# Six gather steps beside each dense block instead of four, with 76 dense blocks instead of 82

## What was changed

Six gather steps stand beside each dense block, and 76 blocks are dense, so there is room for 76 x 6 = 456 steps a round and 22 blocks go by gathers alone. The list of blocks is kept in sets of eight bytes of which six are used, so that VectorE can still read it as whole words; the memset of that list and the DMA that brings it grow with it. In rounds two and three a fetch of six is issued as three, a wait for the first half of the other buffer's dense block, and three. Tiles that hold one set (`msg`, `idx`, `hot_g`) grow with `G`.

```diff
-END = 82
-WITH = 41
+END = 76
+WITH = 38
...
-    G = 4
+    G, GW = 6, 8
...
-    STEPS = SPAD + ES * P
-    MORE = (SPAD - BESIDE) // (2 * G)
+    SETS = SPAD // G
+    STEPS = SETS * GW + ES * P
+    MORE = (SETS - 2 * GI) // 2
...
-            V.memset(steps[0:1, 0:G], 0).then_inc(s_zero, 1)
+            V.memset(steps[0:1, 0:GW + SETS * GW], 0).then_inc(s_zero, 1)
...
-                    bs = load_blocks((it * 2 + j + 1) * (G // 4), G)
+                    bs = load_blocks((it * 2 + j + 1) * (GW // 4), GW)
...
-                def g_fetch(it, j):
+                def g_fetch(it, j, spread=False):
                     pool.wait_ge(staged[r][j], it + 1)
                     pool.sem_inc(claimed, 1)
                     for k in range(G):
+                        if spread and k == G // 2:
+
+                            pool.wait_ge(a_used[1 - j][0], it + (1 + (r - 1) * ITERS + j))
+                            pool.sem_inc(claimed, 1)
                         s = j * G + k
                         pool.indirect_dma_start(msg[:, s, 0:3 * width_of[r]], None, y_tab[r], bass.IndirectOffsetOnAxis(
                             ap=idx[:, s:s + 1], axis=0)).then_inc(gathered[r][j], 16)
 
                 with pool.Fori(0, GI) as i:
                     for j in range(2):
-                        g_fetch(i, j)
+                        g_fetch(i, j, r > 0)
...
-            sp.dma_start(steps[:, G:G + STEPS], row(steps_dram)).then_inc(s_path_in, 16)
+            sp.dma_start(steps[:, GW:GW + SETS * GW].rearrange("a (s e) -> a s e", e=GW)[:, :, 0:G],
+                         row(steps_dram[0:SETS * G]).rearrange("a (s e) -> a s e", e=G)).then_inc(s_path_in, 16)
+            sp.dma_start(steps[:, GW + SETS * GW:GW + STEPS], row(steps_dram[SPAD:SPAD + ES * P])).then_inc(s_path_in, 16)
```

More of the change, by code:

```diff
@@ L146, in gnn_program @@
     assert UNION >= YW >= BLOCKS * D and G * F1 <= 512 and 0 < GI <= ITERS and all(b <= 2 * GI or b - n >= 2 * GI for n, b in ((r[1], r[0] + r[1]) for r in REG)) and B0 >= 0 and DB % 2 == 0 and WPB % HB == 0
-    assert all(n % 2 == 0 and s0 % P == 0 and sum(d) * WD // wd % RING == 0 for _, n, wd, ds, s0 in REG for d in ds) and HIS % 2 == 0 and SPAD >= T + BLOCKS - 1 + 2 * G
+    assert all(n % 2 == 0 and s0 % P == 0 and sum(d) * WD // wd % RING == 0 for _, n, wd, ds, s0 in REG for d in ds) and HIS % 2 == 0 and (SETS - SETS % 2) * G >= T + BLOCKS - 1
     ctx = ExitStack()
@@ L168, in gnn_program @@
         path_dram = nc.dram_tensor("path_dram", [PATH], I16).ap()
-        steps_dram = nc.dram_tensor("steps_dram", [STEPS], U8).ap()
+        steps_dram = nc.dram_tensor("steps_dram", [SPAD + ES * P], U8).ap()
         base_dram = nc.dram_tensor("base_dram", [ES * P], F32).ap()
@@ L182, in gnn_program @@
         path = sb("path", [1, PATH], I16)
-        steps = sb("steps", [1, G + STEPS], U8)
+        steps = sb("steps", [1, GW + STEPS], U8)
         base_e = sb("base_e", [P, ES * P])
@@ L560, in _ @@
             n_more = smallf[:, 15 * CG:15 * CG + 1]
-            step(V.tensor_scalar(n_more, ps[:, 6, 1:2], float(2 * G - 1 - BESIDE), 0.0, ALU.add, ALU.max))
+            step(V.tensor_scalar(n_more, ps[:, 6, 1:2], float(GW - 1 - BESIDE), 0.0, ALU.add, ALU.max))
             step(V.tensor_copy(gidx[:, 0, 0:1], n_more))
-            step(V.tensor_single_scalar(gidx[:, 0, 0:1], gidx[:, 0, 0:1], (2 * G).bit_length() - 1,
+            step(V.tensor_single_scalar(gidx[:, 0, 0:1], gidx[:, 0, 0:1], GW.bit_length() - 1,
                                         op=ALU.arith_shift_right))
             step(V.tensor_copy(n_more, gidx[:, 0, 0:1]))
+            step(V.tensor_scalar(n_more, n_more, float(MORE), None, ALU.min))
             step(V.tensor_scalar(upto[:, 0:TC], upto[:, 0:TC], tail, -float(MID_S), ALU.add, ALU.add))
@@ L672, in _ @@
             step(V.tensor_tensor(w_in[0:D, 1, :], w_in[0:D, 1, :], ident[0:D, 0:D], ALU.add))
-            dve.wait_ge(s_path_in, 48)
+            dve.wait_ge(s_path_in, 64)
             dve.wait_ge(s_zero, 3)
@@ L790, in _ @@
                                         if b0 < 2 * GI:
-                                            bs = load_blocks((it * 2 + j) * (G // 4), G)
+                                            bs = load_blocks((it * 2 + j) * (GW // 4), GW)
                                             dve.wait_ge(gsum[0][1 - j], it + (1 + j))
@@ L863, in _ @@
                 with dve.Fori(0, ESTEPS // EB) as i:
-                    bs = load_blocks(i * (EB // 4) + (SPAD + G - LAG) // 4, EB)
+                    bs = load_blocks(i * (EB // 4) + (SETS * GW + GW - LAG) // 4, EB)
                     for h in range(EB):
@@ L880, in _ @@
                         V.tensor_tensor(to, to, ps[:, b, 0:P], ALU.add).then_inc(e_add, 1)
-                last = load_blocks((SPAD + ESTEPS + G - LAG) // 4, LAG)
+                last = load_blocks((SETS * GW + ESTEPS + GW - LAG) // 4, LAG)
                 for k in range(LAG):
@@ L1464, in _ @@
                     sp.dma_start(dst_rows.bitcast(I32), dst.rearrange("(p c) -> p c", p=TP)).then_inc(s_lde, 16)
-                    sp.wait_ge(s_path_in, 48)
+                    sp.wait_ge(s_path_in, 64)
                     sp.wait_ge(s_pc, len(jobs))
```

## The program it belongs to

```python
def _L0_gnn_ref(x, src, dst, W_fc, b_fc, W_res, b_res):
    agg = jax.ops.segment_sum(x[src], dst, num_segments=n)
    deg = jax.ops.segment_sum(jnp.ones_like(dst, dtype=x.dtype), dst, num_segments=n)
    mean = agg / jnp.maximum(deg, 1.0)[:, None]
    h = jax.nn.relu(jnp.concatenate([x, mean], axis=-1) @ W_fc + b_fc)
    return h + x @ W_res + b_res

def _general_conv(x, edge_attr, src, dst, Wm, bm, We, be, Ws, bs):   # twice, relu between
    msg = x[src] @ Wm + bm + edge_attr @ We + be
    agg = jax.ops.segment_sum(msg, dst, num_segments=x.shape[0])
    return agg + x @ Ws + bs
...
x = _layernorm(x + _L0_gnn_ref(...));  x = _layernorm(x + _L1_gnn_ref(...))
```

## Where the time went without the edit

| what | value |
|---|---|
| time, median of 3 runs | 4080.16 us (4078.81 to 4080.87) |
| profiled execution: its own time, its span | 4078.47 us, 4076.6 us |
| busy over the span: PE, PEld, DVE, ACT, POOL | 83%, 76%, 56%, 43%, 38% |
| gather DMAs issued (L1207) | 984 = 3 x 328, mean 1119 ns busy on POOL |
| dense multiplications (L1051) | 8134 in round one, 16072 in rounds two and three |
| 1300 to 1590 us (round one, late blocks) | PE busy 289.29 of 290, DVE 244.67, ACT 271.82 |
| 3130 to 3200 us (round two) | PE busy 68.99 of 70, DMA share 0.99, 393 GB/s |
| chain that ended last | PE L1051 48%, PE L1074 12% |

### Its profile

The page is one execution under the profiler, slowest core; times in us unless marked ns, Lnnn a source line. Parts: engine busy times, 40 slices in busy tenths (PEclk is TensorE's granted clock), DMA queues, the critical chain, the costliest instruction groups (busy, mean ns, idle before and its releaser), DMA issues.

```text
span 4076.6 us, 116913 instructions
## 1 busy us (share of the span) xinstructions
PE 3390.8 (83%) x40362; PEld 3109.5 (76%) x40362; DVE 2293.9 (56%) x5097; ACT 1736.0 (43%) x2264; POOL 1539.2 (38%) x1915
## 2 busy tenths in 40 slices
PE   0127998889999999677777797999999979999994
PEld 0125888888888888566666686999999979999994
DVE  7357988888888888577777745222222232222224
ACT  0014567778999999577777733000000120000000
POOL 7602122223444444222222215444444454444441
PEclk9758999999999999899999978999999999999997
DMA  2470345555665666466666626999999789999994
GB/s 91 72 70 29 129 168 203 202 203 227 247 238 234 240 246 247 169 188 186 188 188 186 191 60 214 389 388 390 390 390 392 288 310 390 393 393 390 393 393 173
DMA packets 313488, 1006.55 MB, mean 247 GB/s; under 512 B 139166, under 2 KB 232357, under 8 KB 249890
## 3 DMA queue, kind: packets, MB, share of 16 engines
q1 hardware_dynamic: 278870, 950.82, 63.2%
q0 software_dynamic: 34560, 54.98, 4.8%
HBM read 719.77 MB, written 289.08 MB: 247 GB/s over the span
## 4 chain that ended last, share of the span: by engine, by line
PE 67%; DVE 11%; issue 9%; ACT 4%; POOL 3%; DVEq 3%; DMA 2%; ACTq 0%; SPq 0%; POOLq 0%
PE ps L1051 48%; PE ps L1074 12%; ACT union L1357 3%; DVE union L869 3%; DVE union L756 3%; PE ps L1121 2%; PE ps L1043 2%; DVE abuf L880 2%; DVEq L434 1%; PE ps L1011 1%; DVEq L880 1%; POOL union L1161 1%; ACT abuf L1339 1%; PE ps L965 1%; POOL abuf L1161 1%
## 5 line engine op out<-in xcount | busy, mean ns | idle before, releaser
L1207 POOL DMA_INDIRECT msg<-y_tab,idx x984 | 1101.3, 1119 | 1664.3 <-ACT idx L1318 1395.3
L1051 PE MATMUL ps<-union,abuf 128*128 128x192 bf16 x16072 | 1378.2, 246 | 47.2 <-DMA abuf<-a_dram 27.6
L1051 PEld LDWEIGHTS ps<-union,abuf 128*128 128x128 f16 x16072 | 1318.7, 98 | 74.5 <-issue 41.0
L1339 ACT ACTIVATE abuf<-ps 128x784 f16<-128x784 f32 x1312 | 1077.4, 824 | 251.4 <-PE ps L1074 220.5
L756 DVE TENSOR_TENSOR union<-lane,union 128x1568 f16<-128x1568 f16 (+3 forms) x1536 | 1007.7, 708 | 86.6 <-PE ps L1074 57.3
L1051 PE MATMUL ps<-early,abuf 128*128 128x195 bf16 x8134 | 921.0, 249 | 0.1
L1051 PEld LDWEIGHTS ps<-early,abuf 128*128 128x128 f16 x8134 | 731.4, 99 | 114.6 <-issue 0.2
L1074 PE MATMUL ps<-union 128*128 128x392 f16 (+2 forms) x4480 | 738.1, 290 | 82.4 <-DVE union L756 45.8
L1318 ACT ACTIVATE idx<-src_g 128x4 int32 (+1 forms) x246 | 49.7, 203 | 1399.4 <-PE ps L1043 1388.2
L1121 PE MATMUL ps<-union 128*64 128x128 f32 x7280 | 479.9, 278 | 171.9 <-ACT union L1357 158.5
L1121 PEld LDWEIGHTS ps<-union 128*64 128x64 f32 x7280 | 394.4, 137 | 257.6 <-DVE abuf L880 194.4
(11 more groups left out here) (226 smaller groups left out, 1298.2 us busy)
## 6 DMA issues: line engine op xcount, KB each, us to landing
abuf<-a_dram SPq DMA_DIRECT2D x328, 1568.0 KB
a_dram<-abuf SPq DMA_DIRECT2D x82, 3136.0 KB
union<-in_edge_attr_dram SPq DMA_DIRECT2D x728, 160.0 KB, 2.4
msg<-y_tab,idx POOLq DMA_INDIRECT x984, 7.0
y_tab<-union SPq DMA_DIRECT2D x28, 336.0 KB, 2.9
y_tab<-early SPq DMA_DIRECT2D x7, 682.5 KB, 10.0
abuf<-x_pad SPq DMA_DIRECT2D x7, 448.0 KB
abuf<-x_pad SPq DMA_DIRECT2D x14, 224.0 KB, 2.8
```

The source lines that it names most:

```text
L1051: last = nc.tensor.matmul(ps[:, bank, 0:3 * width_of[r]], abuf[:, buffer, hi * P:(hi + 1) * P], ycols[r][:, hi, :], start=hi == 0, stop=hi ...
L1207: pool.indirect_dma_start(msg[:, s, 0:3 * width_of[r]], None, y_tab[r], bass.IndirectOffsetOnAxis(ap=idx[:, s:s + 1], axis=0)).then_inc(ga ...
L1339: A.activation(abuf[:, j, :].rearrange("p (h w d) -> p w h d", w=WPB, d=WD) [:, w:w + 2, :, :], ps[:, w % 4:w % 4 + 2, 0:WIN].rearrange("p ...
```

## A guess before measuring

Blocks follow without a gap: TensorE paces round one, TensorE and the DMA engines both pace rounds two and three. From about 4080 us, -56 (round one), -56 (rounds two and three) and +2 (start) give 3970 us, range 3940 to 4010.

## Measured

The edit cost 2.4% of the run time.

The changed kernel takes 4175.73 us (median of 8 runs, 4172.22 to 4182.73) against 4078.51 us for the kernel before (8 runs): ratio 1.024, 95% interval 1.0229 to 1.0252. It is slower by 97 us.

What follows compares the result with a forecast made beforehand.

Steps and rivals of the forecast that it cites:

- round one, -56 us: Dense blocks of round one: six fewer save 85 us, more gather multiplication costs 21, early VectorE work some 8; -56 us.
- 0.27 was said: Late block of round one, set by TensorE: more gather multiplication lengthens it by 0.27 us, 21 us in all.
- 1.2 was said: VectorE in round one: two additions and a larger one-hot tile add about 1.2 us a block, just what its wait holds.
- rounds two and three, -28 us each: Dense blocks of rounds two and three: 82 taking 717 us become 76 taking 689 us, -28 us a round.
- I take 9.06 us: Period of one dense block in rounds two and three after the change, 8.74 us before; 76 blocks make 689 us.
- 0.27 us of matmuls on TensorE: Rounds two and three: TensorE, busy throughout, adds 0.27 us a block for the added gather steps.
- 0.40 us of time on the DMA engines: Rounds two and three: DMA engines, at 0.99, take two more gathers a block of 0.20 us each, 0.40 us.
- the six gathers need 7.6 us of GpSimd, within the period: GpSimd in rounds two and three: six gathers at 1.26 us need 7.6 us a block, less than the block's period.
- the wait for half a block is over before the first three are issued: GpSimd's fetches in rounds two and three: the half-block wait ends before its first three gathers are issued; no size given.
- The rival, 4119 us: Slower end: VectorE's 1.2 us on every round-one block (+91 against 64), later periods 9.5 us (+5 a round); slower: chance 0.04.

## Review

### Why the prediction was wrong

**The main cause.** When GpSimd issues gathers one behind the other, TensorE pauses between instructions that wait for nothing in the program. In rounds two and three a run of four gathers had cost 0.27 us of pauses in the kernel before; a run of six cost 3.33 us. With two of the six fetches per block left out in these rounds, and every multiplication kept, the pauses vanished (0.02 us a block), a block took 8.70 us in place of 10.56, and the kernel 3901.67 us in place of 4175.73.

**Right: round one, -56 us.** The six dense blocks fewer and the two gather steps more gave 1332.6 to 1270.4 us, -62 us. A late block grew by 0.20 us where 0.27 was said. VectorE's added work went into its wait (1.30 to 0.58 us); with the 0.20 us by which the block grew it came to about 0.92 us where 1.2 was said.

**Wrong: rounds two and three, -28 us each; they took 84 and 90 us more.** The step that failed is "I take 9.06 us": it priced the two gathers as 0.27 us of matmuls on TensorE and 0.40 us of time on the DMA engines, and put the pace between the two sums. Both terms held: a set of 18 gather matmuls took 0.73 us in place of 0.54, and 6.5% of 4188 us over 1368 gathers is again 0.20 us each. But the block took 10.56 us. With all the added multiplications kept and only four fetches issued a block it took 8.70 us, 0.03 less than before (0.19 us of matmuls had come in, and 0.23 us of pauses had gone); with only a third of the gathered bytes it took 10.74 us and with a quarter fewer dense bytes 10.40 us, so the DMA engines did not set it. Whether six fetches without pauses would have given the 9.06 us is not shown: every run with six fetches a block had 1.24 us of pauses or more. The price was on neither engine's bill. Of the 1.86 us between 8.70 and 10.56, 1.38 us are pauses. The granted clock, 0.93 to 0.97 in two stretches of round two and 1.00 there before, accounts, by an estimate, for much of the rest: at 0.95, their mean, 10.56 us lose 0.53. One dense block after such a pause:

```profile
2499.56 9.91 PE ps L1053 x98
...
2510.03 8.16 PE ps L1053 x98
```

The first, behind a set that had come apart, had some of its 98 matmuls at the lower of the two clock levels (1.2 GHz): from 2500.2 to 2503.6 us the granted clock was 0.50; the second, without a pause before it, took 8.16 us. This chain lists pieces in order of time: start, us, what.

**Wrong in part, and in what was made of it: that the six gathers need 7.6 us of GpSimd, within the period, and that the wait for half a block is over before the first three are issued.** The first is true. The second was true of a third of the sets: of 144 in rounds two and three (from 30 us after the start of each) 48 went out as six in a row, and in 95 the fourth fetch waited. And where the wait was over, this was the danger and not the comfort: those 48 sets cost 3.33 us each, 48 x 3.33 = 160 us. With the wait between the third and the fourth fetch taken out altogether, the kernel took 4439.71 us.

**The sign was in the trace before.** It shows TensorE's weight loads idle for "issue" 44 times in 600 us, 18.4 us in all. They stand behind GpSimd's runs of four fetches, about 5 us after the first of them starts. Here this small wait, which no semaphore explains and which keeps time with another engine, was a limit already touched; the change put half as much again on it.

**The rival, 4119 us** through late blocks on VectorE and periods of 9.5 us from small packets, had the right side and the wrong reasons: VectorE did not hold the late blocks of round one (it still waits 0.58 us in one), and with gathered rows of a third of the bytes the kernel was as slow as with whole ones (1.028 and 1.024 times the kernel before).

**What is not settled.** Why gathers on GpSimd hold up TensorE's stream is not shown. Excluded by runs are the number of TensorE's instructions (10.37 us a block with those of before), the dense bytes and the gathered bytes. Code loading is excluded by the trace: from 2460 to 3250 us two packets of code came, of 16 and of 8 KB and both before 2471 us,

```profile
q8 instruction: 1, 0.02, 0.0%
q14 instruction: 1, 0.01, 0.0%
```

while the loop ran some 37 times. The Trainium skill, page "Runtime: NRT & Kernel Launch", section "Instruction fetch mechanics", says that a taken branch to code outside the current two-page window of the instruction store stalls for a fetch of it, and that TensorE's store holds 2048 instructions. Were this loop, of some 476 instructions of TensorE, such a case, each pass would bring packets; after 2471 us the trace has none, which agrees with a loop that stays in that store. Not separated are the issuing itself and the transfers that each gather starts (16 packets of 3072 bytes and 16 of 4 in the trace); the timing of the packets does not decide it, since packets with gathered rows moved in 54% of the changed kernel's pause time and in 42% of all the time of these two rounds. The total time of issuing alone is not the price: with the same six fetches a block (6 x 1.26 = 7.6 us) the pauses were 1.38 us in the change, 2.80 without the wait in a set, and 2.42 with this wait moved to two thirds of a block; with four fetches a block they were 0.25 us in the kernel before, with four in a row, and 0.02 with mostly three and one. But no run kept all six fetches of a block truly apart, so that what six single ones cost stays open.

### What to carry to other kernels

Before putting more work on an engine because it has idle time, look, on the engine that sets the pace, for short waits that the program doesn't explain, and see which other engine they keep time with. Here, indirect DMAs issued by GpSimd cost TensorE time when more than three or four stand in a row, so their number per block is a resource of its own, beside GpSimd's time and the DMA engines'. When a change adds one kind of work in several places, leaving out one place at a time (the fetches without the multiplications, the multiplications without the fetches) finds the price in two runs.

### What the runs showed of the hardware

- In the pauses, TensorE gets about five weight loads and five matmuls in 1.4 us (2772.88 to 2774.30 us in the timeline after: five matmuls, then ten more), where a dense block runs 98 of each in 8.16 us. With the wait moved to two thirds of a block, six dense matmuls even started singly, 0.72 us apart (2768.71 to 2772.33 us). The pauses begin about 4.7 us after the first fetch of a run of six starts and end about 1.3 us after the last has been issued.
- What waits for TensorE can start late beside such fetches: the set of matmuls at 2762.36 us ended by the trace at 2763.09 us, but ScalarE, which waits for it, began at 2764.76 us; in the kernel with four fetches, at a time when none was being issued, it followed in 0.14 us (2755.72 + 0.72 to 2756.58 us). The trace does not say whether the signal or ScalarE was late.
- Round one showed none of it with six gathers in a row as well, beside a VectorE that is 88% busy there (175.73 us of those from 1400 to 1600). A fetch took longer to issue:

```profile
1313.45 1.58 POOL L1213 DMA_INDIRECT msg<-y_tab,idx  x1 [3.90 <-ACT idx L1324]
1315.34 1.62 POOL L1213 DMA_INDIRECT msg<-y_tab,idx  x1 [0.30 <-issue]
1317.26 1.68 POOL L1213 DMA_INDIRECT msg<-y_tab,idx  x1 [0.30 <-issue]
```

- That is 1.9 us from one to the next in place of 1.26. The Trainium skill, page "SBUF — State Buffer", section "SBUF: two separate sides", says that VectorE can lock GpSimd out of a port they share and so slow a DMA that GpSimd issues; the longer fetches beside a busy VectorE agree with it. The same section says that a DMA cannot be slowed by a compute operation "and vice versa". The runs here don't show a DMA's data slowing TensorE either (dense and gathered bytes did not matter), but they do show pauses of TensorE that come with GpSimd's gathers. Whether the slower issue is what spares TensorE in round one was not tried; it also runs fewer instructions there, 20.7 matmuls and weight loads per us between 1400 and 1600 us against 25.4 in round three of the kernel before (3350 to 3550 us).
